# Two residual attentions with their feed-forward layers: the setup without products of one row, an output bias on GpSimd, a weight load on ScalarE's queue

## The edit

The second attention's keys and values are computed without any product of one row. Its key bias is added by ScalarE as the keys leave PSUM (and by VectorE for the small parts); the mask multiplies the finished keys on GpSimd, much later, in steps 74 and 80; the value bias is added by ScalarE when the attention's normalized output is copied (onT). Keys and values get PSUM buffers of their own and other steps. ScalarE makes the constant rows of the score operands instead of VectorE, and the order in which GpSimd builds the two key operands is swapped. The output bias, times tanh of the gate, is added to x by GpSimd, for each token, ahead of VectorE's update. The eight loads of the second local attention's weights are issued by ScalarE, one in each of steps 14 to 21 of the first MLP.

```diff
-def load_attention_weights(sp, g, l):
-    a = g.a
-    sp.dma_start(g.wqkv[:, :], a["L0_ffn_wqkv"][l]).then_inc(g.s_aw, 16)
-    sp.dma_start(g.lwo[:, :].rearrange("p (c d) -> p c d", d=D), a["L0_ffn_wo"][l].rearrange("(c p) d -> p c d", p=P))\
-        .then_inc(g.s_aw, 16)
-    for i, name in enumerate(("L0_ffn_q_scale", "L0_ffn_k_scale")):
-        v = a[name][l]
-        sp.dma_start(g.scl[:, LD * i:LD * i + LD], v.partition_broadcast(P)).then_inc(g.s_aw, 16)
-        lo = 2 * LD + LD * i
-        sp.dma_start(g.scl[:, lo:lo + LD // 2], v[LD // 2:LD].partition_broadcast(P)).then_inc(g.s_aw, 16)
-        sp.dma_start(g.scl[:, lo + LD // 2:lo + LD], v[0:LD // 2].partition_broadcast(P)).then_inc(g.s_aw, 16)
+def load_attention_weights(eng, g, l, part):
+
+    a, (i, j) = g.a, divmod(part - 2, 3)
+    if part == 0:
+        src, dst = a["L0_ffn_wqkv"][l], g.wqkv[:, :]
+    elif part == 1:
+        src, dst = a["L0_ffn_wo"][l].rearrange("(c p) d -> p c d", p=P), g.lwo[:, :].rearrange("p (c d) -> p c d", d=D)
+    else:
+        v, lo = a[("L0_ffn_q_scale", "L0_ffn_k_scale")[i]][l], (LD * i, 2 * LD + LD * i, 2 * LD + LD * i + LD // 2)[j]
+        of = (slice(0, LD), slice(LD // 2, LD), slice(0, LD // 2))[j]
+        src, dst = v[of].partition_broadcast(P), g.scl[:, lo:lo + of.stop - of.start]
+    eng.dma_start(dst, src).then_inc(g.s_aw, 16)
...
+        self.ps_k = [[self.ps_a, self.ps_b], [self.ps_b, self.ps_c]]
+        self.ps_v0 = [t[:, 512 * i:512 * i + 512] for t in (self.ps_c, self.ps_a) for i in range(2)]
+        self.ps_v1 = [t[:, 512 * i:512 * i + 512] for t in (self.ps_b, self.ps_c) for i in range(2)]
...
-            for p in (0, HALF):
-                sp.dma_start(self.maski[1][p:p + 1, :], rows[1]).then_inc(self.s_row1, 16)
+            masks = [a[i].rearrange("b s -> (b s)") for i in ("mask_BxS2_if1", "mask_BxS2_ik0")]
+            sp.dma_start(self.maski[0][HALF:HALF + 1, :], masks[0].rearrange("(o n) -> o n", o=1)).then_inc(self.s_row0, 16)
             for i in range(2):
                 sp.dma_start(self.maskci[SC * i:SC * i + SC, :], a["mask0T"]).then_inc(self.s_mc, 16)
+            load_twice(sp, g.wk[1][:, :], a["L1_xattn_WkT"], self.s_key1)
+            load_bias_twice(sp, g.bk, a["L1_xattn_bk"], self.s_bk)
             sp.dma_start(self.wv[1][:, :], a["L1_xattn_WvT"]).then_inc(self.s_val1, 16)
-            sp.dma_start(self.bv[:, :], a["L1_xattn_bv"].rearrange("(o d) -> o d", o=1)).then_inc(self.s_val1, 16)
-            load_twice(sp, g.wk[1][:, :], a["L1_xattn_WkT"], self.s_key1)
-            load_twice(sp, self.bk[:, :], a["L1_xattn_bk"].rearrange("(o d) -> o d", o=1), self.s_key1)
+            sp.dma_start(g.bvc, col(a["L1_xattn_bv"])).then_inc(self.s_bk, 16)
...
+            sp.dma_start(self.maski[1][:, :], masks[1].partition_broadcast(P)).then_inc(self.s_row1, 16)
...
     def product_k(self, pe, l, i):
-        g, src = self.g, (self.ctxT, self.ctxm)[l]
         for j in range(2):
             at = slice(512 * j, 512 * j + 512)
-            if l:
-                pe.matmul(self.ps_k[l][i][:, at], self.bk[:, P * i:P * i + P], self.mrow[:, at], start=True, stop=False)
-            m = pe.matmul(self.ps_k[l][i][:, at], g.wk[l][:, P * i:P * i + P], src[:, at], start=not l, stop=True)
+            m = pe.matmul(self.ps_k[l][i][:, at], self.g.wk[l][:, P * i:P * i + P], self.ctxT[:, at], start=True, stop=True)
         m.then_inc(self.s_k, 1)
 
     def product_v(self, pe, l, q, ps):
 
-        if l:
-            pe.matmul(ps, self.g.ones_row[:, :], self.bv[:, :].unsqueeze(1).broadcast_to([1, 4, D]), start=True, stop=False)
         for i in range(4):
             b = 4 * q + i
             for lo, at, n in ((0, SC * b - SC, P),) if b else ((0, SC * (B - 1), SC), (SC, 0, SC)):
-                m = pe.matmul(ps[lo:lo + n, D * i:D * i + D], self.ctxT[:, at:at + n], self.wv[l][:, :], start=not l, stop=not l or i == 3)
+                m = pe.matmul(ps[lo:lo + n, D * i:D * i + D], self.ctxT[:, at:at + n], self.wv[l][:, :], start=True, stop=True)
         return m
...
-        if s == 0:
-            pe.wait_ge(self.s_clear, 1)
-            pe.wait_ge(self.s_mr, 1)
+        if s == 1:
             pe.wait_ge(self.s_kl, 1)
-            for j in range(2):
-                at = slice(512 * j, 512 * j + 512)
-                m = pe.matmul(self.ps_a[:, at], g.ones_row[:, :], self.mrow[:, at], start=True, stop=True)
-            m.then_inc(self.s_bc, 1)
-            pe.wait_ge(self.s_kl, 2)
             for q in (2, 3):
                 self.product_v(pe, 0, q, self.ps_v0[q]).then_inc(self.s_vp, 1)
-        if s in (1, 2):
-            if s == 1:
-                pe.wait_ge(self.s_val1, 32)
-            for i in range(2):
-                q = 2 * (s - 1) + i
-                if s == 1:
-                    pe.wait_ge(self.s_ve, 3 + i)
-                else:
-                    pe.wait_ge(self.s_v1, 1 + i)
+        if s == 2:
+            pe.wait_ge(self.s_key1, 32)
+            pe.wait_ge(self.s_kl, 2)
+            self.product_k(pe, 1, 0)
+            pe.wait_ge(self.s_ve, 2)
+            self.product_k(pe, 1, 1)
+        if s == 3:
+            pe.wait_ge(self.s_val1, 16)
+            for q in range(4):
+                pe.wait_ge(self.s_kl, 3 + q // 2)
                 self.product_v(pe, 1, q, self.ps_v1[q]).then_inc(self.s_vq, 1)
...
     def copy_k(self, act, l, i):
         act.wait_ge(self.s_k, 2 * l + i + 1)
-        act.activation(self.g.kT[l][:, B * SC * i:B * SC * i + B * SC], self.ps_k[l][i][:, :], ACT.Copy).then_inc(self.s_ks, 1)
+        act.activation(self.g.kT[l][:, B * SC * i:B * SC * i + B * SC], self.ps_k[l][i][:, :], ACT.Identity,
+                       bias=self.g.bk[:, i:i + 1] if l else 0.0).then_inc(self.s_ks, 1)
...
-        if s in (2, 3):
-            for q in (2 * s - 4, 2 * s - 3):
+        if s in (3, 4):
+            for q in (2 * s - 6, 2 * s - 5):
                 act.wait_ge(self.s_vq, q + 1)
                 act.activation(g.vall[1][:, 512 * q:512 * q + 512], self.ps_v1[q], ACT.Copy).then_inc(self.s_v1, 1)
-        if s in (3, 4):
-            self.copy_k(act, 1, s - 3)
-        if s == 4:
+        if s == 2:
+            act.wait_ge(self.s_bk, 80)
+            for i in range(2):
+                self.copy_k(act, 1, i)
+        if s == 5:
             act.wait_ge(self.s_g, 32)
             act.activation(g.tg, g.graw, ACT.Tanh).then_inc(self.s_tanh, 1)
...
+        low, src = self.g.kT[l][HALF:P, B * SC * i:B * SC * i + B * SC], self.ps_k[l][i][HALF:P, :]
+        if l:
+            v.scalar_tensor_tensor(out=low, in0=src, scalar=self.g.bk[HALF:P, i:i + 1], in1=low, op0=ALU.add, op1=ALU.subtract)\
+                .then_inc(self.s_kl, 1)
+        else:
+            v.tensor_tensor(low, src, low, ALU.subtract).then_inc(self.s_kl, 1)
...
-            v.wait_ge(self.s_row1, 32)
-            v.tensor_scalar(self.mrow[:, :], self.maski[1][0:1, :], 0.0, None, ALU.not_equal).then_inc(self.s_mr, 1)
...
-            v.wait_ge(self.s_bc, 1)
-            v.tensor_tensor(self.ctxm[:, :], self.ctxT[:, :], self.ps_a[:, :], ALU.mult).then_inc(self.s_cm, 1)
             for q in (2, 3):
                 self.masked_v(v, q)
-        if s in (3, 4):
-            self.small_parts(v, 1, s - 3)
+        if s == 3:
+            for i in range(2):
+                self.small_parts(v, 1, i)
+        if s == 6:
+            v.wait_ge(self.s_row1, 16)
+            v.tensor_scalar(g.mask1[:, :], self.maski[1][:, :], 0.0, None, ALU.not_equal).then_inc(self.s_mr, 1)
+            self.pad_row(v, 1)
...
-        if s == 2:
-            p.wait_ge(self.s_row1, 32)
-            self.pad_row(p, 1)
+            p.wait_ge(self.s_mk, 1)
+        if s in (2 * T + 10, 2 * T + 16):
+            i = (s - 2 * T - 10) // 6
+            if i == 0:
+                p.wait_ge(self.s_mr, 1)
+                p.wait_ge(self.s_kl, 4)
+            else:
+                p.wait_ge(self.s_km, 1)
+            k = g.kT[1][:, B * SC * i:B * SC * i + B * SC]
+            p.tensor_tensor(k, k, g.mask1[:, :], ALU.mult).then_inc(self.s_km, 1)
...
+            for part in range(8):
+                load_attention_weights(sp, self.g, 0, part)
...
-            m = pe.matmul(ps_w[:, 0:D], self.onT[n % 2][:, :], g.wo[l][:, :], start=True, stop=not l)
-            if l:
-                m = pe.matmul(ps_w[:, 0:D], g.ones_row[:, :], g.bfc[:, :], start=False, stop=True)
-            m.then_inc(self.s_w, 1)
+            pe.matmul(ps_w[:, 0:D], self.onT[n % 2][:, :], g.wo[l][:, :], start=True, stop=True).then_inc(self.s_w, 1)
...
+        if s == -3:
+            act.wait_ge(self.setup.s_tri, 16)
+            for t in self.qlm:
+                act.activation(t[HALF:P, :].rearrange("p (i t) -> p i t", i=2),
+                               g.tri[HALF:P, :].unsqueeze(1).broadcast_to([HALF, 2, P]), ACT.Copy).then_inc(self.s_cr, 1)
+            for t in self.khm:
+                act.activation(t[HALF:P, :].rearrange("p (h k) -> p h k", k=SC),
```

(125 more changed lines are left out.)

3 lines of the change are left out of this document (removed).

## The computation

```python
x = x + jnp.tanh(g_xattn[0]) * _L0_xattn_ref(_layernorm(x, axis=-1), ctx_1024, ctx_1024, mask_BxS2_if1, ...)
x = x + jnp.tanh(g_ffn[0]) * _L0_ffn_ref(_layernorm(x, axis=-1), ...)      # two layers of local attention and MLP
x = x + jnp.tanh(g_xattn[1]) * _L1_xattn_ref(_layernorm(x, axis=-1), ctx_1024, ctx_1024, mask_BxS2_ik0, ...)
x = x + jnp.tanh(g_ffn[1]) * _L1_ffn_ref(_layernorm(x, axis=-1), ...)      # routed experts
...
def _L1_xattn_ref(query, key, value, mask, Wq, bq, Wk, bk, Wv, bv, Wfc, bfc):
    Q = _split_heads(query @ Wq.T + bq, B)
    K = _split_heads(key @ Wk.T + bk, B)
    V = _split_heads(value @ Wv.T + bv, B)
    energy = jnp.einsum('bhqd,bhkd->bhqk', Q, K) / scale
    energy = jnp.where(mask[:, None, None, :] == 0, jnp.float32(-10000000000.0), energy)
    attention = jax.nn.softmax(energy, axis=-1)
    x = jnp.einsum('bhqk,bhkd->bhqd', attention, V)
    x = x.transpose(0, 2, 1, 3).reshape(B, -1, HID_DIM)
    return x @ Wfc.T + bfc
```

## Where the time went without the edit

| | |
|---|---|
| time, median of 3 runs | 1270.78 us (1269.67 to 1273.89) |
| the profiled execution's own time, and its span | 1272.81 us, 1270.9 us |
| busy: PE, DVE, ACT, POOL | 92%, 81%, 75%, 68% |
| chain that ended last | PE 71%, ACT 8%, DVE 7%, issue 7%, POOL 4% |

### One profiled run, no edit

One profiled execution on the slowest core, in us unless ns is written; L12 is line 12 of the kernel. 1 busy time (PEld: TensorE's weight loads), 2 busy tenths in 40 slices (PEclk: granted clock), 3 DMA queues, 4 the chain that ended last, 5 costly groups with the idle time before them and its releaser, 6 DMA issues.

```text
span 1270.9 us, 34469 instructions
## 1 busy us (share of the span) xinstructions
PE 1166.9 (92%) x11848; PEld 983.7 (77%) x11848; DVE 1026.1 (81%) x2368; ACT 955.8 (75%) x2545; POOL 859.6 (68%) x1110
## 2 busy tenths in 40 slices
PE   7788976799999998887999999989889998999997
PEld 4377764588888878875888888789767776999997
DVE  3299985899999975677999999858878886688887
ACT  2299984799999985446999999865588986666664
POOL 6188873899999983338999999833576762334332
PEclk8699997999999999998999999999989999999999
DMA  6000000000000001210001200001000000000000
GB/s 181 1 2 2 2 10 7 10 11 10 10 11 10 13 4 23 62 27 8 11 11 27 60 11 13 4 19 31 13 1 1 2 1 2 8 14 13 14 14 13
DMA packets 56555, 21.74 MB, mean 17 GB/s; under 512 B 44689, under 2 KB 54975, under 8 KB 56386
## 3 DMA queue, kind: packets, MB, share of 16 engines
q1 hardware_dynamic: 55154, 19.22, 6.2%
q10 hardware_dynamic: 1232, 0.33, 0.1%
HBM read 9.06 MB, written 2.10 MB: 9 GB/s over the span
## 4 chain that ended last, share of the span: by engine, by line
PE 71%; ACT 8%; DVE 7%; issue 7%; POOL 4%; SPq 1%; DMA 1%; ACTq 0%; DVEq 0%; POOLq 0%
PE m_ps_h L1401 7%; PE m_ps_y L1413 7%; PE a_ps_s L902 5%; PE a_ps_b L994 5%; PE a_ps_t L1005 5%; PE a_ps_t L969 4%; PE a_ps_a L929 4%; PE a_ps_qk L886 3%; PE x_ps_t L575 3%; PE a_ps_s L941 2%; ACT x_khm L636 2%; PE a_ps_qk L888 2%; PE a_ps_qk L887 2%; PE x_ps_s L531 2%; PE f_ps_g L1269 2%
## 5 line engine op out<-in xcount | busy, mean ns | idle before, releaser
L1057 ACT ACTIVATE a_e<-a_ps_s,a_stat 128x128 f32<-128x128 f32 x512 | 226.7, 477 | 4.5 <-DVE a_stat L1126 4.4
L1192 POOL TENSOR_TENSOR a_stat<-a_stat,small 128x16 f32<-128x16 f32 x64 | 187.2, 2925 | 5.3
L1182 POOL TENSOR_TENSOR a_e<-a_e,a_stat 128x1024 f32<-128x1024 f32 x64 | 121.2, 1893 | 8.3 <-DVE a_stat L1105 8.3
L1057 ACT ACTIVATION_READ_ACCUMULATOR a_e<-a_ps_s,a_stat 128x1 f32 x512 | 115.8, 226 | 0.0
L729 DVE TENSOR_REDUCE x_stat<-x_ps_s 128x16 f32<-128x1024 f32 x64 | 78.3, 1224 | 41.2 <-PE x_ps_s L532 41.2
L1299 ACT ACTIVATE f_gl<-f_ps_g,vec 128x128 f32<-128x128 f32 (+1 forms) x192 | 55.8, 361 | 59.7 <-PE f_ps_g L1269 59.6
L1401 PE MATMUL m_ps_h<-m_hT,w 128*128 128x128 f32 x768 | 96.1, 283 | 0.0
L1200 POOL TENSOR_TENSOR a_rot<-a_rot,a_stat 128x512 f32<-128x512 f32 x64 | 90.1, 1407 | 5.0
L1413 PE MATMUL m_ps_y<-w,m_up 128*128 128x128 f32 x768 | 91.1, 275 | 1.5 <-DVE m_yw L1448 1.5
L1401 PEld LDWEIGHTS m_ps_h<-m_hT,w 128*128 128x128 f32 x768 | 90.8, 196 | 0.0
L1434 ACT ACTIVATE m_up<-m_ps_h 128x512 f32<-128x512 f32 x96 | 57.1, 598 | 43.5 <-PE m_ps_h L1401 43.5
(11 more groups left out here) (182 smaller groups left out, 3782.1 us busy)
## 6 DMA issues: line engine op xcount, KB each, us to landing
a_h<-y SPq DMA_DIRECT2D x64, 32.0 KB
f_h<-y SPq DMA_DIRECT2D x64, 32.0 KB
out_dram<-x SPq DMA_DIRECT2D x32, 64.0 KB, 1.5
a_h<-y SPq DMA_DIRECT2D x64, 31.8 KB
f_h<-y SPq DMA_DIRECT2D x64, 31.8 KB
wqkv<-in_L_ffn_wqkv_dram SPq DMA_DIRECT2D x2, 768.0 KB, 5.0
w<-in_L_ffn_w_dram SPq DMA_DIRECT2D x2, 768.0 KB, 5.5
x<-in_x_dram SPq DMA_DIRECT2D x1, 768.0 KB, 5.6
```

The costliest lines, as they stand in the source:

```text
L1057: act.activation(self.e[n % 2][:, P * i:P * i + P], ps_s[:, P * i:P * i + P], ACT.Exp, bias=stat[:, 24 + i:25 + i], scale=stat[:, root:roo ...
L1182: p.tensor_tensor(e3, e3, self.stat[n % UNROLL][:, 16:24].unsqueeze(2).broadcast_to([P, 8, P]), ALU.mult)\
L1192: p.tensor_tensor(t[:, 48:64], t[:, 32:48], g.neg_half.broadcast_to([P, 16]), ALU.pow).then_inc(self.s_n, 1)
```

## Expected

TensorE was taken to bound the kernel up to about 66 us, with one pipeline of stages behind. Setup, loads and output bias: 1270.8 - 18 - 4 - 8 = about 1241 us, range 1229 to 1255 us.

## Measured

Change in run time: -2.6%.

The changed kernel takes 1238.76 us (median of 4 runs, 1237.56 to 1241.28) where the kernel before takes 1270.22 us beside it: a ratio of 0.9743, with a 95% interval from 0.9716 to 0.977. The profiled executions have spans of 1239.5 and 1270.9 us, 31.4 us apart.

A forecast was written before the change was run, and what follows sets the result against it.

The forecast's parts named there:

- The setup's 18 us: Setup, before the first attention: without the one-row products and the keys' shared buffer, the fourth token's score starts some 18 us earlier.
- The clock of 0.57: Setup, 20 to 40 us: TensorE's granted clock while the one-row products run, about the lower level of 1.2 GHz.
- The loads: 4 us forecast: First MLP: spreading the eight weight loads from the sync queue over ScalarE closes TensorE's hole, about 4 us gained.
- The output bias: 8 us forecast: Second attention: the bias product holds 11.4 us of the chain; ScalarE and VectorE take back a part, so 8 us gained.
- That other engines would take over: Second attention: ScalarE's and VectorE's pieces in the chain take back a part of 11.4 us, leaving 8 us.
- GpSimd's addition has slack: Second attention: GpSimd's addition of the output bias has three steps of slack before its result is read.

## Afterwards

### Why the prediction came out near the time, and which steps missed

**The main cause.** Most of the gain, 22.6 of 31.4 us, is the removal of eight products of one row (matmuls that contract a single row, here a bias with a row of ones or of the mask) from the setup. Left out of the kernel before, with its order and buffers kept, the first attention's last score reduction came at 172.1 us instead of 194.7, and the time fell from 1271.9 to 1248.7 us; the full change brings it to 171.0. Put back into the changed kernel as dead products, whose results are overwritten, they moved it from 171.0 to 193.6 us. So 22.6 of the setup's 23.7 us are these products. Everything else that the change does to the setup (order, buffers, copies on ScalarE instead of VectorE, no more products that spread the mask) has about 1 us left.

**How they cost that much.** About half goes with the one row, and most of that, by the estimate below, with TensorE's clock. With eight products of 128 rows in the same places, of the same columns, the last reduction came at 181.5 us in the old order and at 182.3 us in the new one. One row instead of 128 thus costs 13.2 us (194.7 - 181.5) and 11.3 us (193.6 - 182.3); the rest, 9.4 and 11.3 us, is what eight such products of 128 rows cost there, at 0.86 us each at full clock and with some stretches at half clock. The traces show how: with dead products of one row the clock stood at 0.51 and 0.55 of full speed (near the lower level, 1.2 GHz) from 20 to 60 us, with 128 rows at 0.77 and 1.00; a real key product of 512 columns behind them took 2.01 and 0.86 us. Not all of that is the clock: at the lower level a key product of 128 rows among its like took 1.71 us, and 2.00 to 2.01 where one-row products alternate with the others. Over the 12 products and blocks that took 2.00 to 2.02 us each in that stretch this is 3 to 4 us (an estimate from these two times); why alternating takes longer stays open.

The Trainium skill, TensorE: Matmul & The Clock Gate, section What's actually happening, says that the gate on TensorE's clock is set "based on how busy the PE has been recently". By that the two kernels would have been alike from 22 to 28 us, where TensorE was busy all the time in both. The measurement decides: with one row the clock stood at 0.50 there, with 128 rows at 0.92 to 1.00.

**The setup's 18 us were right in cause and too small.** The step added the one-row products' time in the chain (14.6 us) and VectorE's work on the keys over a shared buffer (2.5 us), 17.1 us, and took some 18. The second part is hardly there: with the one-row products gone and the shared buffer kept, the last reduction came only 1.1 us later than in the changed kernel. What the sum missed is that the real products between them were slow as well, 2.01 us for what takes 0.86 us at full clock, and became fast with the others gone: 23.7 us. The clock of 0.57 was quoted, but only as a level at which the removed products ran, not as something that they caused and that the remaining work paid for.

**The loads: 4 us forecast, about 2 us measured.** In the kernel before TensorE had a hole in the first MLP, busy 0.88 of 5 us at 520 to 525 us: the sync engine issued the second local attention's eight loads at 511 to 516 us, ahead of the rows that the next tokens need. The hole stood for the loads' place in that queue, rightly: with the loads put back there it returned (TensorE busy 2.65 of 5 us), and the MLP was 2.2 us longer. The step that failed is taking the hole's length as the gain: of the 2.2 us only 0.4 was left at the first exponential of the next local attention (1.1 in the mean of four kernels with the loads on the sync queue and four without), and the time, 1239.5 us, does not differ from the changed kernel's. Against the kernel before the MLP is shorter by 1.5 us only (80.1 to 78.6). A cost that the forecast left out is in there: the change also puts two mask multiplications of 2.12 us into GpSimd's program in this MLP. At the second one an instruction of VectorE takes 1.97 us instead of 0.33 to 0.35 and TensorE loses about 1 of 5 us, with a weight load beside it and without one, where the kernel before lost nothing. No run moves the multiplications alone, so that they are the cause is likely and not shown.

**The output bias: 8 us forecast, about 4 us measured.** The product of one row stood in the second attention's chain with 0.41 us per token, and taking it away shortened two tokens from 9.33 to 9.13 us only, because VectorE's subtraction of the maximum and ScalarE's pieces became the chain. That other engines would take over was said, but for a smaller part. With the bias back on TensorE, from the second attention's first reduction to the experts' first activation it took 161.9 us again, as before, against 157.8. Half of these 4.1 us is not in the steps at all: from the first to the last reduction it is 146.5 against 144.5 us, and from there to the experts 15.4 against 13.3. At this hand-over the clock falls to 0.50 in both kernels, and the last two one-row products took 0.72 and 0.73 us with the bias on TensorE.

**GpSimd's addition has slack, as forecast.** It adds the output bias in 0.45 us per token, and the trace shows no engine that waited for it.

So 1241 us lay 2 us from the measured 1238.8 by luck: one term was 6 us too small and two were 6 us too large together. About 2 us (31.4 - 23.7 - 1.5 - 4.1) that appear at the borders of the local attentions and in the second MLP, which the change does not touch, stay unexplained. Single profiles differ by as much between kernels that do the same work: from the first attention's last reduction to the first exponential of the local attention behind it, it was 37.1 us in the changed kernel and 39.3 us with only the loads put back on the sync queue.

### What to carry to other kernels

A bias or a mask as a product of one row looks free on an engine that is there anyway, but in this setup, where such products alternate with real ones, TensorE stayed at half clock and the real products paid too. Add the bias in the copy out of PSUM, which happens in any case. When a stretch runs at the lower clock, ask what in it keeps the clock there, and price the whole stretch at both levels. Taking 0.4 us per token out of a chain where three engines are busy 83 to 94% of the time gave what the next engine left, here a quarter of it in the steps themselves. Work moved to an engine off the chain need not be free either: beside a multiplication of 2.12 us on GpSimd an instruction of VectorE took 1.97 us instead of 0.33 to 0.35, and TensorE waited for it.

### What was not expected of the hardware

The number of contraction rows moved the clock: with the same instructions, columns and order, TensorE stayed at the lower level with one row (0.51 and 0.55 of full speed) and returned to the upper with 128 rows (0.77 and 1.00). Behind two other one-row products, which spread the mask at 13.5 to 15.4 us in the kernel before, the clock was 0.51 in 16 to 18 us with TensorE busy throughout; in the changed kernel, which lacks them, it was 1.00 there, but no run takes out these two alone. A product of one row also takes longer at full clock: in the second attention with the bias on TensorE it took 0.41 us for 128 columns where the 128-row product ahead of it took 0.22 us.
